# A transformer layer on one core: the first batch's key split reads and writes PSUM, and GpSimd adds epsilon to the variances

## The chip, the cores and the metric

The kernel runs on one core of one Trainium2 chip. The metric is the device time of one execution in microseconds; lower is better. All times are in microseconds (us) unless marked ns. The engines are TensorE (PE, with PEld for its weight loads), VectorE (DVE), ScalarE (ACT), GpSimd (POOL) and SyncE (SP), which issues most of the DMAs. A name such as L679 is a line of the kernel before.

## The reference

The input x is 8 batches of 512 tokens of 128 features. All is float32.

```python
x = x + attention(layernorm(x))
x = x + experts(layernorm(x))

def layernorm(x, eps=1e-05):
    m = mean(x, -1); v = var(x, -1)
    return (x - m) / sqrt(v + eps)

# attention: q, k, v = tlin(x); 16 heads of 8 features
#   tlin(x, w, s, b) = einsum("bsh,oh->bso", x, w) * s + b
#   softmax(q k^T / sqrt(8)) v, then tlin again
# experts: softmax over 10 gate logits, the two largest; those below 8 name real experts,
#   their weights are divided by their sum; 8 experts of 128 x 128 with a bias
```

## The kernel before

The program is one software pipeline over the 8 batches. It runs in *bodies*, numbered -2 to 9, of 64 *slots* each. In body b the attention of batch b is computed: in each slot TensorE makes one tile of transposed scores (L877, into one of three PSUM banks `a_bank`), whose exponential ScalarE takes (L613), and one tile of plain scores (L891, into one of four PSUM banks `d_bank`), whose row maximum VectorE takes (L679), 31 slots ahead of the exponentials. Every fourth slot or so comes a group of products with the values (L909, `pv_bank`). All else is placed into slots by tables: the first norm, queries and keys of batch b + 2, the output projection, second norm and gate of batch b - 1, the experts of batches b - 1 and b - 2. Each engine runs its list strictly in order and waits for the others by semaphores that count up.

Bodies -2 and -1 are the opening. There TensorE first issues warm-up matmuls on constants (L864, 40 at the start, 30 more into `pv_bank` ahead of the first scores). From slot 33 of body -1 on it makes score tiles for VectorE's maxima.

**The split of queries and keys.** Scores are made from bfloat16 parts: a float32 query or key is the sum of three bfloat16 parts in `qk_parts` (index n is 0 for queries, 1 for keys). ScalarE copies the projection from PSUM with scale and bias: for batch 0 once as bfloat16 (the first part, L595) and once as float32 into `qk_full` in SBUF (L599). `split_qk` (L327) then makes the second part, the rest, and from the rest the third part. For batch 0 GpSimd splits the queries and VectorE the keys (L809), at the same time, VectorE with the rest in `k_rest`; for the later batches GpSimd does both. Each part goes out by DMAs (L342) into `q_rows` and `k_rows`, from which TensorE takes its operands. The first scores wait for all twelve DMAs of the lower half: SyncE issues the queries' and two of the keys', ScalarE's queue the rest of the keys', and the last of these is the one of the keys' third part.

**The two norms.** VectorE makes statistics of the four token tiles (L647, L829), aggregates them to mean and variance (L653, L836), and adds 1e-5 to the four variances (L658, L840, one instruction of 128x4). GpSimd subtracts the mean (L464, L502), raises variance plus epsilon to the power -0.5 (L467, L505) and multiplies (L470, L509); TensorE transposes the product (L950, L980). For batch 0's first norm and the last batch's second norm VectorE subtracts and multiplies itself, and GpSimd only takes the power (L515, L553). The aggregate stands in slot 11 for the first norm and slot 19 for the second, the epsilon in the slot behind it; between them VectorE takes one row maximum. So bodies 0 to 5 hold an epsilon add of a first norm and bodies 1 to 8 one of a second norm; two more stand in the opening, 16 in all.

The semaphore `ln1` counts three steps of VectorE for each batch's first norm, `ln2` three for each second norm; `pool_ln1` and `ln2_centred` count two steps of GpSimd for each.

## Time and profile before

| | us |
|---|---|
| median of 3 runs | 488.47 |
| lowest and highest of them | 488.18, 488.79 |
| the profiled execution, device time | 488.75 |
| its span in the trace | 486.9 |
| TensorE busy | 457.1 (94%) |
| VectorE busy | 428.5 (88%) |
| ScalarE busy | 330.9 (68%) |
| GpSimd busy | 268.7 (55%) |

The busy times are sums over the span. TensorE's matmuls are pipelined, so its share is no measure of how near its peak it works. The chain that ended last is followed back from the last instruction, at each step to whatever released it; time off that chain costs nothing. The mean granted clock of TensorE over the span was 0.996 of full speed.

### The profile page before, as it was taken

What the parts mean: (1) busy time and instruction counts of PE and PEld (TensorE: products, weight loads), DVE (VectorE), ACT (ScalarE), POOL (GpSimd) and SP (SyncE); (2) the same over time, 40 slices, a digit from 0 to 9 for tenths busy, and PEclk for the clock granted to TensorE, in tenths of its full rate; (3) what the DMA queues carried; (4) which work ended last, traced back from release to release, by engine and by line L of the source; (5) the groups of instructions that cost most, each with busy time, mean ns of one, the idle gap of its engine ahead of it and who ended that gap; (6) DMA issues with size and microseconds to landing.
All of it is one profiled execution on the core that took longest, in us unless ns stands there. A gap on an engine that the chain in (4) does not pass through costs nothing.

```text
span 486.9 us, 8624 instructions
## 1 busy us (share of the span) xinstructions
PE 457.1 (94%) x2884; PEld 152.6 (31%) x2886; DVE 428.5 (88%) x922; ACT 330.9 (68%) x635; POOL 268.7 (55%) x412
## 2 busy tenths in 40 slices
PE   6899999999999999999999999999999999999895
PEld 5433222432223322332223322332223322322241
DVE  6799899989899899989999899989998999975257
ACT  2126898786786768687786768687786777777410
POOL 7849371345355665748755665748753346152554
PEclk9999999998999999999999999999999999999999
DMA  7302100210021001200021001200021000000001
GB/s 260 131 24 84 35 3 13 94 35 3 1 86 54 1 3 63 93 8 1 24 88 51 2 2 62 96 6 3 23 81 58 3 3 24 3 1 26 0 1 43
DMA packets 19499, 19.40 MB, mean 40 GB/s; under 512 B 3832, under 2 KB 17022, under 8 KB 19455
## 3 DMA queue, kind: packets, MB, share of 16 engines
q1 hardware_dynamic: 18654, 18.19, 11.2%
q10 hardware_dynamic: 800, 0.66, 0.4%
q8 instruction: 23, 0.38, 0.3%
q14 instruction: 22, 0.17, 0.1%
HBM read 3.23 MB, written 2.10 MB: 11 GB/s over the span
## 4 chain that ended last, share of the span: by engine, by line
PE 59%; DVE 30%; ACT 5%; issue 3%; POOL 1%; DMA 0%; POOLq 0%; DVEq 0%; ACTq 0%
DVE neg_max L679 21%; PE pv_bank L909 18%; PE a_bank L877 12%; PE d_bank L988 7%; PE d_bank L891 5%; PE a_bank L988 3%; ACT probs L613 3%; PE a_bank L955 3%; PE d_bank L984 2%; PE d_bank L975 1%; ACT xn_t L576 1%; PE d_bank L959 1%; PE d_bank L965 1%; PE d_bank L929 1%; DVE ctx_tok L699 1%
## 5 line engine op out<-in xcount | busy, mean ns | idle before, releaser
L679 DVE TENSOR_REDUCE neg_max<-d_bank 128x1 f32<-128x512 f32 x512 | 324.0, 680 | 21.2 <-PE d_bank L891 19.8
L613 ACT ACTIVATE probs<-a_bank 128x512 f32<-128x512 f32 x512 | 274.2, 595 | 69.9 <-PE a_bank L877 68.7
L891 PE MATMUL d_bank<-k_rows,q_rows 64*128 64x512 bf16 x512 | 163.6, 384 | 5.6 <-DVE neg_max L679 3.4
L877 PE MATMUL a_bank<-q_rows,k_rows 64*128 64x512 bf16 x512 | 158.1, 383 | 9.9 <-ACT probs L613 3.2
L909 PE MATMUL pv_bank<-probs,v_ones 128*32 128x512 f32 x1024 | 137.3, 608 | 0.8 <-ACT probs L613 0.7
L877 PEld LDWEIGHTS a_bank<-q_rows,k_rows 64*128 64x128 bf16 x512 | 36.5, 94 | 158.1 <-ACT probs L613 109.9
L454 POOL TENSOR_TENSOR max_parts<-neg_max,zeros 128x16 bf16<-128x16 f32 x32 | 7.0, 220 | 95.6 <-DVE neg_max L679 95.5
L489 POOL TENSOR_TENSOR sum<-prod 128x512 f32<-128x512 f32 x29 | 36.8, 1271 | 22.2 <-DVE prod L717 19.8
L891 PEld LDWEIGHTS d_bank<-k_rows,q_rows 64*128 64x128 bf16 x512 | 37.4, 93 | 28.7 <-DVE neg_max L679 24.6
L988 PE MATMUL d_bank<-w_exp,xn_t 128*128 128x512 f32 x78 | 43.0, 639 | 0.0
L717 DVE TENSOR_TENSOR prod<-d_bank,combine_w 128x512 f32<-128x512 f32 x35 | 23.9, 685 | 15.1 <-PE d_bank L988 14.7
L482 POOL TENSOR_TENSOR prod<-prod,combine_w 128x512 f32<-128x512 f32 (+1 forms) x22 | 23.7, 1078 | 22.1 <-DVE prod L717 17.9
L576 ACT COPY prod<-a_bank 128x512 f32<-128x512 f32 x23 | 13.5, 585 | 30.3 <-PE a_bank L988 30.3
L909 PEld LDWEIGHTS pv_bank<-probs,v_ones 128*32 128x32 f32 x1024 | 20.3, 108 | 41.6 <-issue 34.6
L576 ACT COPY xn_t<-a_bank 128x512 f32<-128x512 f32 x16 | 9.4, 589 | 28.1 <-PE a_bank L950 20.1
L988 PE MATMUL a_bank<-w_exp,xn_t 128*128 128x512 f32 x50 | 25.5, 594 | 0.0
L537 POOL CAST qk_parts<-qk_full 128x512 bf16<-128x512 f32 x14 | 8.5, 609 | 30.0 <-ACT qk_full L599 30.0
L492 POOL TENSOR_TENSOR sum<-sum 128x256 f32<-128x256 f32 x29 | 21.0, 725 | 2.3
L330 POOL TENSOR_TENSOR qk_parts<-qk_full,qk_parts 128x512 bf16<-128x512 f32 x15 | 17.4, 1157 | 3.3 <-ACT qk_full L599 2.2
L576 ACT COPY max_rows<-a_bank 16x512 bf16<-16x512 bf16 x32 | 17.9, 558 | 1.8 <-PE a_bank L946 1.8
L335 POOL TENSOR_TENSOR qk_parts<-qk_rest,qk_parts 128x512 bf16<-128x512 f32 x15 | 17.7, 1180 | 1.2
L332 POOL TENSOR_TENSOR qk_rest<-qk_full,qk_parts 128x512 f32<-128x512 f32 x15 | 17.3, 1154 | 0.0
(123 smaller groups left out, 487.0 us busy)
## 6 DMA issues: line engine op xcount, KB each, us to landing
q_rows<-qk_parts SPq DMA_DIRECT2D x96, 64.0 KB, 2.1
k_rows<-qk_parts SPq DMA_DIRECT2D x86, 64.0 KB, 2.1
x_all<-x SPq DMA_DIRECT2D x8, 256.0 KB, 6.2
layer_out<-y SPq DMA_DIRECT2D x8, 256.0 KB, 2.0
k_rows<-qk_parts ACTq DMA_DIRECT2D x10, 64.0 KB, 2.2
w_exp<-experts SPq DMA_DIRECT2D x1, 512.0 KB
q_rows<-max_rows SPq DMA_DIRECT2D x32, 16.0 KB
q_rows<-zero_rows SPq DMA_DIRECT2D x6, 64.0 KB
```

The source lines that it names most:

```text
L335: eng.tensor_tensor(qk_parts[:, n, 2, :], rest[:, :], qk_parts[:, n, 1, :], ALU.subtract).then_inc(qk_split[n], 1)
L482: pool.tensor_tensor(prod[:, t % 2, raw, :], prod[:, t % 2, raw, :], combine_w[:, b % 2, t, raw].unsqueeze(2).to_broadcast(four), ALU.mult ...
L489: pool.tensor_tensor(sum4[:, :, :], prod[:, t % 2, 0:4, :], prod[:, t % 2, 4:8, :], ALU.add)\
L492: pool.tensor_tensor(sum2[:, :, :], sum4[:, 0:2, :], sum4[:, 2:4, :], ALU.add).then_inc(mixed, 1)
L576: act.copy(to, of).then_inc(a_done, 1)
L613: act.activation(probs[:, a % NPROBS, :], a_tile("st", a)[:, :], ACT.Exp).then_inc(a_done, 1)
L679: V.reduce_max(neg_max[:, n % 2, t, c:c + 1], d_tile("s", u)[:, :], AX_X, negate=True)\
L717: V.tensor_tensor(prod_of(dve, b, name), bank[:, :].rearrange("p (e d) -> p e d", e=4), combine_w[:, b % 2, t, 4 * half:4 * half + 4].unsq ...
L877: T_.matmul(a_tile("st", a)[:, :], k_rows[b % 2][strip, pair, keys], q_rows[b % 2][strip, pair, :], start=True, stop=True).then_inc(a_fill ...
L891: T_.matmul(d_tile("s", u)[:, :], q_rows[b % 2][strip, pair, queries], k_rows[b % 2][strip, pair, :], start=True, stop=True).then_inc(d_fi ...
L909: last = T_.matmul(pv_bank[32 * c:32 * c + 32, :], v_ones[b % 2][:, at:at + 32], probs[:, (SLOTS * b + 4 * beat + c) % NPROBS, :], start=b ...
L988: last = T_.matmul(bank[:, :], xn2_t[:, b % 2, P * t:P * t + P], w_exp[:, 512 * half:512 * half + 512], start=False, stop=True)
```

## The change

It has two parts.

For batch 0's keys ScalarE writes the float32 copy back into the PSUM bank that it reads (an `a_bank`), not into `qk_full`. VectorE's split takes that bank as its full operand, and keeps the rest in the last `d_bank`, not in `k_rest`, which is gone. Each of the three instructions then has one operand in PSUM and one (`qk_parts`) in SBUF. The query split on GpSimd and all later splits stay as they are.

VectorE no longer adds epsilon: its 16 instructions are gone. GpSimd adds a constant tile `eps` to the variances instead, in each norm ahead of its subtraction, or ahead of its power where VectorE subtracts. `ln1` and `ln2` now count two steps for each batch, `pool_ln1` and `ln2_centred` three, and the power waits for the add. The tile `eps` is one more memset among GpSimd's first instructions, on which TensorE's warm-up waits.

```diff
-        def split_qk(eng, b, n, rest):
+        def split_qk(eng, b, n, full, rest):
 
             eng.wait_ge(qk_split[n], 4 * b + 1)
-            eng.tensor_tensor(qk_parts[:, n, 1, :], qk_full[:, n, :], qk_parts[:, n, 0, :],
-                              ALU.subtract).then_inc(qk_split[n], 1)
-            eng.tensor_tensor(rest[:, :], qk_full[:, n, :], qk_parts[:, n, 0, :],
-                              ALU.subtract).then_inc(qk_split[n], 1)
+            eng.tensor_tensor(qk_parts[:, n, 1, :], full, qk_parts[:, n, 0, :], ALU.subtract).then_inc(qk_split[n], 1)
+            eng.tensor_tensor(rest[:, :], full, qk_parts[:, n, 0, :], ALU.subtract).then_inc(qk_split[n], 1)
...
             pool.memset(neg_half[:, :], -0.5)
+            pool.memset(eps[:, :], EPS)
...
             def normalise(b):
                 cols = slice(QT * b, QT * b + QT)
-                pool.wait_ge(ln1, 3 * b + 2)
+                pool.wait_ge(ln1, 2 * b + 2)
+                pool.tensor_tensor(var_eps[:, cols], mean_var[:, cols, 1], eps[:, :], ALU.add).then_inc(pool_ln1, 1)
                 pool.tensor_tensor(x_centred[:, :, :], x_all[:, cols, :], per_token(mean_var[:, cols, 0]),
                                    ALU.subtract).then_inc(pool_ln1, 1)
-                pool.wait_ge(ln1, 3 * b + 3)
+                pool.wait_ge(pool_ln1, 3 * b)
...
             def normalise2(b):
-                pool.wait_ge(ln2, 3 * b + 2)
+                pool.wait_ge(ln2, 2 * b + 2)
+                pool.tensor_tensor(var_eps2[:, :], mean_var2[:, :, 1], eps[:, :], ALU.add).then_inc(ln2_centred, 1)
                 pool.tensor_tensor(x1_centred[:, :, :], x1[:, b % 2, :, :],
                                    per_token(mean_var2[:, :, 0]), ALU.subtract).then_inc(ln2_centred, 1)
-                pool.wait_ge(ln2, 3 * b + 3)
+                pool.wait_ge(ln2_centred, 3 * b + 1)
...
-            pool.wait_ge(ln1, 3)
+            pool.wait_ge(ln1, 2)
+            pool.tensor_tensor(var_eps[:, 0:QT], mean_var[:, 0:QT, 1], eps[:, :], ALU.add).then_inc(pool_ln1, 1)
+            pool.wait_ge(pool_ln1, 1)
             pool.tensor_tensor(rstd[:, 0:QT], var_eps[:, 0:QT], neg_half[:, :], ALU.pow).then_inc(pool_ln1, 1)
...
                         elif name == "norm2" and b == B - 1:
-                            pool.wait_ge(ln2, 3 * B)
+                            pool.wait_ge(ln2, 2 * B)
+                            pool.tensor_tensor(var_eps2[:, :], mean_var2[:, :, 1], eps[:, :], ALU.add)\
+                                .then_inc(ln2_centred, 1)
+                            pool.wait_ge(ln2_centred, 3 * B - 2)
                             pool.tensor_tensor(rstd2[:, :], var_eps2[:, :], neg_half[:, :], ALU.pow)\
...
-                    act.activation(qk_full[:, n, :], bank[:, :], ACT.Identity,
+                    whole = bank[:, :] if name == "k" and b == 0 else qk_full[:, n, :]
+                    act.activation(whole, bank[:, :], ACT.Identity,
...
-            def variance(b):
-                dve.wait_ge(ln1, 3 * b + 2)
-                V.tensor_scalar(var_eps[:, QT * b:QT * b + QT], mean_var[:, QT * b:QT * b + QT, 1], EPS, None, ALU.add)\
-                    .then_inc(ln1, 1)
...
-            split_qk(dve, 0, 1, k_rest)
+
+            split_qk(dve, 0, 1, a_tile("k", 0)[:, :], d_bank[ND - 1])
...
-                        if s == VAR2_AT:
-                            dve.wait_ge(ln2, 3 * b + 2)
-                            V.tensor_scalar(var_eps2[:, :], mean_var2[:, :, 1], EPS, None, ALU.add).then_inc(ln2, 1)
-                        if s == VAR2_AT and b == B - 1:
+                        if s == CENTRE2_AT and b == B - 1:
+                            dve.wait_ge(ln2, 2 * B)
                             V.tensor_tensor(x1_centred[:, :, :], x1[:, b % 2, :, :], per_token(mean_var2[:, :, 0]),
```

VectorE in the opening, from the statistics of batch 1 to the first row maxima, before:

```order
L647 BN_STATS stats<-x_all 128x6 x4
L653 BN_AGGR mean_var<-stats 128x2 x4
L658 TENSOR_SCALAR var_eps<-mean_var 128x4
L330 TENSOR_TENSOR qk_parts<-qk_full,qk_parts 128x512
L332 TENSOR_TENSOR k_rest<-qk_full,qk_parts 128x512
L335 TENSOR_TENSOR qk_parts<-k_rest,qk_parts 128x512
L688 SCALAR_TENSOR_TENSOR v_ones<-d_bank,vec_all 128x64x8
L679 TENSOR_REDUCE neg_max<-d_bank 128x1 x42
```

The same place in the changed kernel, whose line numbers are its own:

```order
L654 BN_STATS stats<-x_all 128x6 x4
L660 BN_AGGR mean_var<-stats 128x2 x4
L330 TENSOR_TENSOR qk_parts<-a_bank,qk_parts 128x512
L331 TENSOR_TENSOR d_bank<-a_bank,qk_parts 128x512
L333 TENSOR_TENSOR qk_parts<-d_bank,qk_parts 128x512
L690 SCALAR_TENSOR_TENSOR v_ones<-d_bank,vec_all 128x64x8
L681 TENSOR_REDUCE neg_max<-d_bank 128x1 x42
```

The epsilon add is gone from VectorE's list and the three split steps name PSUM banks; nothing else moved.

GpSimd at the same place, from the clearing of `q_rows` to batch 1's first norm, before:

```order
L512 MEMSET q_rows 128x2048
L515 TENSOR_TENSOR rstd<-var_eps,neg_half 128x4
L516 MEMSET q_rows 128x2048
L517 MEMSET k_rows 128x2048
L330 TENSOR_TENSOR qk_parts<-qk_full,qk_parts 128x512
L332 TENSOR_TENSOR qk_rest<-qk_full,qk_parts 128x512
L335 TENSOR_TENSOR qk_parts<-qk_rest,qk_parts 128x512
L464 TENSOR_TENSOR x_centred<-x_all,mean_var 128x512
L467 TENSOR_TENSOR rstd<-var_eps,neg_half 128x4
L470 TENSOR_TENSOR xn<-x_centred,rstd 128x512
```

And in the changed kernel:

```order
L513 MEMSET q_rows 128x2048
L516 TENSOR_TENSOR var_eps<-mean_var,eps 128x4
L518 TENSOR_TENSOR rstd<-var_eps,neg_half 128x4
L519 MEMSET q_rows 128x2048
L520 MEMSET k_rows 128x2048
L330 TENSOR_TENSOR qk_parts<-qk_full,qk_parts 128x512
L331 TENSOR_TENSOR qk_rest<-qk_full,qk_parts 128x512
L333 TENSOR_TENSOR qk_parts<-qk_rest,qk_parts 128x512
L463 TENSOR_TENSOR var_eps<-mean_var,eps 128x4
L464 TENSOR_TENSOR x_centred<-x_all,mean_var 128x512
L467 TENSOR_TENSOR rstd<-var_eps,neg_half 128x4
L470 TENSOR_TENSOR xn<-x_centred,rstd 128x512
```

An add of 128x4 stands ahead of the power of batch 0 and ahead of the subtraction of batch 1; the other 14 norms get theirs in the same way. The lists of TensorE and SyncE are the same in both kernels, and ScalarE's differs only in the tile that one instruction writes.

## Rows read from the trace of the kernel before

Lines of the kernel before; where a row names x4 or the like, that many instructions are merged.

**Rows 1.** The page: shares of the chain that ended last, by engine.

```profile
PE 59%; DVE 30%; ACT 5%; issue 3%; POOL 1%; DMA 0%; POOLq 0%; DVEq 0%; ACTq 0%
```

**Rows 2.** The chain of waits in order of time, opening: start us, us, what.

```profile
13.61 1.52 DVE qk_parts L330
...
18.17 2.02 DMA k_rows<-qk_parts
20.66 13.86 DVE neg_max L679 x23
```

**Rows 3.** Timeline, opening: start us, us, engine line op out<-in [idle before <-releaser].

```profile
14.66 1.48 POOL L335 TENSOR_TENSOR qk_parts<-qk_rest,qk_parts 128x512 bf16<-128x512 f32 x1
...
16.42 0.59 SPq L342 DMA_DIRECT2D q_rows<-qk_parts  x1
...
12.55 6.42 PE L864 MATMUL pv_bank<-warm_tile,identity_bf 128*128 128x512 bf16 x29
...
18.60 0.38 PE L864 MATMUL pv_bank<-warm_tile,identity_bf 128*128 128x512 bf16 x1
20.23 0.40 PE L891 MATMUL d_bank<-k_rows,q_rows 64*128 64x512 bf16 x2 [1.26 <-DMA k_rows<-qk_parts]
```

**Rows 4.** Timeline of VectorE and TensorE, first batch's norm.

```profile
6.71 0.69 DVE L670 TENSOR_TENSOR xn<-x_centred,rstd 128x512 f32<-128x512 f32 x1 [1.19 <-POOL rstd L515]
...
7.94 0.95 PE L950 MATMUL a_bank<-identity,xn 128*128 128x128 f32 x4
```

**Rows 5.** Instructions by tile, prod: durations in ns (min/median/max).

```profile
L717 DVE TENSOR_TENSOR prod<-d_bank,combine_w x35: 673/691/693, 126.0 to 471.1; 128x512 f32<-128x512 f32 x35
```

**Rows 6.** Instructions by tile, var_eps, the same columns.

```profile
L658 DVE TENSOR_SCALAR var_eps<-mean_var x8: 170/657/694, 4.8 to 310.5; 128x4 f32<-128x4 f32 x8
L840 DVE TENSOR_SCALAR var_eps<-mean_var x8: 170/653/658, 100.4 to 467.2; 128x4 f32<-128x4 f32 x8
```

**Rows 7.** Timeline of GpSimd and VectorE, second norm of body 2.

```profile
154.56 1.04 POOL L502 TENSOR_TENSOR x_centred<-x,mean_var 128x512 f32<-128x512 f32 x1 [2.59 <-DVE mean_var L836]
...
154.97 0.65 DVE L840 TENSOR_SCALAR var_eps<-mean_var 128x4 f32<-128x4 f32 x1
...
161.63 1.29 DVE L679 TENSOR_REDUCE neg_max<-d_bank 128x1 f32<-128x512 f32 x2 [1.23 <-PE d_bank L891]
```

**Rows 8.** The chain of waits in order of time, bodies 0 and 6.

```profile
48.01 0.69 DVE var_eps L658
...
374.34 0.57 DVE var_eps L840
```

**Rows 9.** Timeline of TensorE in bodies 0, 1 and 6.

```profile
49.35 0.39 PE L891 MATMUL d_bank<-k_rows,q_rows 64*128 64x512 bf16 x1 [0.47 <-DVE neg_max L679]
...
94.70 0.39 PE L877 MATMUL a_bank<-q_rows,k_rows 64*128 64x512 bf16 x1 [0.25 <-ACT probs L613]
...
375.08 0.38 PE L877 MATMUL a_bank<-q_rows,k_rows 64*128 64x512 bf16 x1
375.56 0.39 PE L891 MATMUL d_bank<-k_rows,q_rows 64*128 64x512 bf16 x1
```

**Rows 10.** The page, groups: x count | busy us, mean ns | idle before.

```profile
L454 POOL TENSOR_TENSOR max_parts<-neg_max,zeros 128x16 bf16<-128x16 f32 x32 | 7.0, 220 | 95.6 <-DVE neg_max L679 95.5
```

**Rows 11.** Timeline of GpSimd and TensorE, second norm of body 6.

```profile
376.08 1.04 POOL L509 TENSOR_TENSOR xn<-x_centred,rstd 128x512 f32<-128x512 f32 x1
...
378.01 0.66 PE L980 MATMUL a_bank<-identity,xn 128*128 128x128 f32 x4
```

**Rows 12.** Timeline of GpSimd and TensorE, second norm of the last batch.

```profile
468.76 1.02 POOL L553 TENSOR_TENSOR rstd<-var_eps,neg_half 128x4 f32<-128x4 f32 x1
...
470.72 0.63 PE L980 MATMUL a_bank<-identity,xn 128*128 128x128 f32 x4
```

**Rows 13.** Busy us by stretch: PE, PEld, DVE, ACT, POOL (instructions), then PEclk, DMA, GB/s.

```profile
112.00:118.00 6.00, 4.88 (x31) 1.59 (x29) 6.00 (x15) 4.65 (x12) 4.56 (x7) 0.99 0.02 4
118.00:121.30 3.30, 3.30 (x15) 0.44 (x13) 3.23 (x10) 1.19 (x2) 0.00 (x0) 0.50 0.02 5
```

More of the change, by code:

```diff
@@ L64 @@
 PV_AT = {1: 2, 0: 35}
-STATS_AT, AGGR_AT, VAR_AT = 10, 11, 12
-STATS2_AT, AGGR2_AT, VAR2_AT = 18, 19, 20
+STATS_AT, AGGR_AT = 10, 11
+STATS2_AT, AGGR2_AT, CENTRE2_AT = 18, 19, 20
 GATE_AT, GATE_EXP_AT = 33, 36
@@ L181, in build @@
         neg_half = sb("neg_half", [P, QT])
+        eps = sb("eps", [P, QT])
         table_warm = sb("table_warm", [P, QT])
@@ L197, in build @@
         qk_rest = sb("qk_rest", [P, S])
-        k_rest = sb("k_rest", [P, S])
         qk_parts = sb("qk_parts", [P, 2, 3, S], BF16)
@@ L518, in _ @@
             a_taken(pool, "q", 0)
-            split_qk(pool, 0, 0, qk_rest)
+            split_qk(pool, 0, 0, qk_full[:, 0, :], qk_rest)
             normalise(1)
@@ L537, in _ @@
                             pool.tensor_copy(qk_parts[:, n, 0, :], qk_full[:, n, :]).then_inc(qk_split[n], 1)
-                            split_qk(pool, b, n, qk_rest)
+                            split_qk(pool, b, n, qk_full[:, n, :], qk_rest)
                     if name in ("split1", "split2", "split3") and 0 <= body < B:
@@ L650, in aggregate @@
             def aggregate(b):
-                dve.wait_ge(ln1, 3 * b + 1)
+                dve.wait_ge(ln1, 2 * b + 1)
                 for t in range(QT * b, QT * b + QT):
@@ L664, in first_norm @@
                 aggregate(0)
-                variance(0)
+                dve.wait_ge(ln1, 2)
                 V.tensor_tensor(x_centred[:, :, :], x_all[:, 0:QT, :], per_token(mean_var[:, 0:QT, 0]),
@@ L668, in first_norm @@
                 dve.wait_ge(dve_centred, 1)
-                dve.wait_ge(pool_ln1, 1)
+                dve.wait_ge(pool_ln1, 2)
                 V.tensor_tensor(xn[:, :, :], x_centred[:, :, :], per_token(rstd[:, 0:QT]), ALU.mult)\
@@ L806, in _ @@
             aggregate(1)
-            variance(1)
             a_taken(dve, "k", 0)
-            split_qk(dve, 0, 1, k_rest)
+            split_qk(dve, 0, 1, a_tile("k", 0)[:, :], d_bank[ND - 1])
             for body in BODIES:
@@ L821, in _ @@
                             aggregate(b)
-                        if s == VAR_AT:
-                            variance(b)
                     b = body - 1
@@ L831, in _ @@
                         if s == AGGR2_AT:
-                            dve.wait_ge(ln2, 3 * b + 1)
+                            dve.wait_ge(ln2, 2 * b + 1)
                             if b > 0:
-                                dve.wait_ge(ln2_centred, 2 * b)
+                                dve.wait_ge(ln2_centred, 3 * b)
                             for t in range(QT):
@@ L837, in _ @@
                             last.then_inc(ln2, 1)
-                        if s == VAR2_AT:
-                            dve.wait_ge(ln2, 3 * b + 2)
-                            V.tensor_scalar(var_eps2[:, :], mean_var2[:, :, 1], EPS, None, ALU.add).then_inc(ln2, 1)
-                        if s == VAR2_AT and b == B - 1:
+                        if s == CENTRE2_AT and b == B - 1:
+                            dve.wait_ge(ln2, 2 * B)
                             V.tensor_tensor(x1_centred[:, :, :], x1[:, b % 2, :, :], per_token(mean_var2[:, :, 0]),
                                             ALU.subtract).then_inc(dve_centred, 1)
-                        if s == VAR2_AT + 1 and b == B - 1:
+                        if s == CENTRE2_AT + 1 and b == B - 1:
                             dve.wait_ge(dve_centred, 2)
-                            dve.wait_ge(ln2_centred, 2 * B)
+                            dve.wait_ge(ln2_centred, 3 * B)
                             V.tensor_tensor(xn2[:, :, :], x1_centred[:, :, :], per_token(rstd2[:, :]), ALU.mult)\
```

4 lines of the change are left out of this document (2 added, 2 removed).

## The prediction

> **What bounds the kernel now.** I read the page first, for the shares of the chain that ended last: TensorE holds 59% of it and VectorE 30% [rows 1]. Neither engine is the bound throughout, so an edit is worth something only where its own piece lies on that chain. I therefore read the chain in order of time through the opening, then looked up each variance add in it, and then the timelines of TensorE, VectorE and GpSimd around those places to see what is late next.
>
> In the opening the chain runs through VectorE's split of the first batch's keys. Its three instructions stand from 13.61 on, one behind the other, until the DMA of the third part starts at 18.17 (2.02 us), then the first score matmul, and from 20.66 the row maxima run without a gap for 13.86 us [rows 2]. TensorE's warm-up matmuls, which stand in its queue ahead of the scores, run from 12.55 and start for the last time at 18.60 (29 in the trace, so 0.216 apart), and the first score matmul at 20.23 has 1.26 us of idle time ahead of it, ended by that DMA [rows 3].
>
> **The key split.** The three instructions take 4.56 us on the chain, 1.52 each, as the first one's row says [rows 2]. The same form, 128x512 with both inputs in SBUF, took 0.69 us at 6.71, when GpSimd had no instruction that reads SBUF beside it [rows 4]. In the split GpSimd works on the queries, step for step beside VectorE; one of its steps stands at 14.66 with 1.48 us [rows 3]. VectorE's only difference to 6.71 is that company, so I read the extra 0.8 us of a step as waiting for GpSimd. The change gives each VectorE instruction one PSUM operand. The nearest row with one PSUM input is the expert product: 35 times, 673 to 693 ns, never longer, though GpSimd is at work beside many of them [rows 5]. I take 0.69 for each: 3 x 0.69 less some overlap is about 2.05 us from 13.61, so the split ends near 15.7 instead of 18.15. No row shows VectorE writing PSUM, or ScalarE writing it. The bounds for one step are 0.67 and 1.52. A faster one would gain nothing, as the next paragraph shows. I take 0.69, since what stretched the old ones is an SBUF input that is gone.
>
> What is late next: with the DMA issued near 15.9 the third key part lands near 17.9. The query's third part is issued by SyncE at 16.42 [rows 3] and by the same 2.0 us lands by 18.5, sooner if GpSimd's step shortens. TensorE's last warm-up starts at 18.60 and the next matmul can follow 0.22 later, at 18.82. So the warm-up becomes the bound and the first score starts 20.23 - 18.82 = 1.41 us sooner. A few hundredths go to the memset of eps that GpSimd now does ahead of TensorE's start: I take **-1.35**. The split may end as late as 16.75 before any of that is lost: 1.05 us per step. Behind it VectorE runs gapless, the rest of the opening waits for it, and so the shift carries over whole.
>
> The Trainium skill speaks against this half: "VectorE: DVE Perf Modes", Rules for kernel authors, advises copying PSUM to SBUF first if many operations follow. Three operations follow here; taken as "no faster than from SBUF" it would leave the opening as it is, which is rival 1.
>
> **The variance adds leave VectorE.** There are 16. Each takes 0.17 us where GpSimd is idle but 0.65 in the median [rows 6]. The one of body 2 at 154.97 shows why: GpSimd's centring began at 154.56 and ended at 155.60, the add began in between and ended at 155.62, with it [rows 7]. The add stands on VectorE's queue behind the aggregate that releases GpSimd, so this repeats in every body. But what it is worth depends on the place. In body 2 VectorE has caught up with TensorE before the next thing depends on it: ahead of 161.63 it sits idle for 1.23 us [rows 7]. The two adds of each of bodies 2 to 5 and the second one of body 1 follow this pattern and are worth 0; so are the two of the opening. Four adds lie on the chain: 0.69 at 48.01 in body 0, one of 0.57 in body 1, 0.57 at 374.34 in body 6, and one more like it in body 7 [rows 8]. For each I ask what TensorE could use.
> - Body 0: TensorE sat 0.47 idle at 49.35 for a row maximum [rows 9] and is then fed one tile at a time at VectorE's pace. I take -0.6 of 0.69.
> - Body 1: a matmul at 94.70 waits for ScalarE's exponentials, not for VectorE [rows 9]; little is left behind it. -0.2 of 0.57.
> - Body 6: matmuls of this kind follow each other at 0.22, yet 375.56 comes 0.48 after 375.08 [rows 9]; 0.26 there and 0.15 at the next one. -0.4, and the same in body 7.
>
> The bounds of each are 0 and its own price. Sum **-1.6**.
>
> **The adds arrive on GpSimd.** The nearest rows for a 128x4 add are the 128x16 one of the maxima's split, 220 ns [rows 10], and the 128x4 power of 1.02 [rows 12]. The bounds are 0 (an added instruction can't gain) and 1.02. I take 0.22, the row of an add, with more elements, and 0.07 for the wait of the power on it: 0.29. Who waits for it:
> - The first batch: the power feeds VectorE's product at 6.71, done 7.40 [rows 4]; TensorE's transposes come at 7.94, straight behind its warm-ups [rows 4]. Covered for up to 0.54.
> - Second norms of bodies 1 to 7: in body 6 the product ends at 376.08 + 1.04 = 377.12 and its transposes start at 378.01 [rows 11], so 0.89 of cover, 0.6 with the add, and still 0.2 when TensorE comes 0.4 sooner.
> - The last batch: GpSimd's power at 468.76 starts straight behind its queue, and TensorE's transposes at 470.72 come right after what it feeds [rows 12]. No cover: +0.29, less 0.08 because VectorE centres one instruction sooner. **+0.2**.
>
> The Trainium skill's "GPSIMD Engine Reference", section 3.1, measures a tensor add at 1.96 times VectorE's. Twice the 0.17 of an undisturbed add [rows 6] would be 0.34, and the sum by it 0.12 higher.
>
> **Sum.** -1.35 - 1.6 + 0.2 = -2.75. The profiled execution took 488.75, so 486.0; that run lies 0.28 above the median of 488.47. I name **485.9**.
>
> **Rivals.**
> 1. The split from PSUM is as slow as before (a write to PSUM costs what the contention did). For it: no row shows that write. Against it: the 35 products. -1.6 + 0.2 gives 487.35. 10%.
> 2. The opening gains, but in the bodies TensorE or ScalarE is late anyway and the four adds give nothing: -1.35 + 0.2 gives 487.6. For it: ScalarE's wait at 94.70. Against it: TensorE's idle time at 49.35. 12%. Both rivals together give about 488.9, 3%.
> 3. The clock. From 118 to 121.3 TensorE ran at 0.50, that is 1.2 instead of 2.4 GHz, after a stretch in which it was busy 4.88 of 6.00 us [rows 13]. VectorE was busy all the while, so undoing it is worth less than the 1.65 us that TensorE's own work would gain; I take 0.8. If it vanishes: 485.2, 7%. If the shifted program meets one more: 486.8, 6%.
> 4. Slower: the add on GpSimd costs what the power costs, 1.02. The path of each norm grows by 1.09. Against the 0.89 of cover that is 0.2 late in each of bodies 1 to 7 (1.4), the gains of bodies 6 and 7 are gone, the opening loses 0.55 and the last batch pays 1.0: -0.8 - 0.6 - 0.2 + 1.4 + 1.0 = +0.8, so 489.55. It decides from an add of about 0.93. Against it: 220 ns for four times the elements. 4%.
>
> **How the numbers follow.** The forecast has 58%; its own range is 485.2 to 486.8. Taking in rivals 1 to 3 leaves about 2 in 10 outside 484.8 to 487.7. A measurement of this kernel can tell some 0.2%, or 1.0 us, from no change. Faster by more than that: the forecast, both clock cases, most of rival 1 and half of rival 2, 0.82. Same: 0.13. Slower: the upper part of rival 4 and a little for the unforeseen, 0.05.
>
> **What would show it.** In the new profile: three VectorE split steps of 0.7 us, the first score matmul near 18.9 with no idle time ahead of it, GpSimd adds of about 0.2 us, no variance add on VectorE, and TensorE's transposes of the first norm in body 0 some 2 us earlier. Wrong would be: split steps over 1.05 us; a score matmul that still waits for a DMA; TensorE waiting at the transposes of a second norm in bodies 1 to 7; or a stretch at 1.2 GHz that was not there.

## The result and the profile after

The changed kernel takes 483.85 us (median of 4 executions, 483.10 to 484.56) against 488.49 (4 executions, 488.18 to 488.79) for the kernel before. The ratio is 0.9905 with a 95% interval of 0.9883 to 0.9926. It is 2.05 us faster than the 485.9 forecast and lies outside the range of 484.8 to 487.7. The profiled execution took 483.10 with a span of 481.3, against 488.75 and 486.9 before: 5.6 less.

The page of the changed kernel, its row of the clock and the chain's shares, answers to [rows 1]. In its lines L889 is what was L891, L875 what was L877, L681 what was L679.

```profile
PEclk9999999999999999999999999999999999999998
...
PE 69%; DVE 19%; ACT 6%; issue 3%; POOL 2%; POOLq 0%; DVEq 0%; ACTq 0%
```

The chain moved from VectorE (30% before, 19% now) to TensorE (59%, now 69%). Such a share says where the chain runs, not what was gained: the 11% are over 50 us, and 5.6 were gained. Nor does it speak of more bodies than the prediction named. Between 40 and 100 us the chain held 40 us of VectorE before and holds none now, in the opening and behind 350 us it lost 5 and 9, and between 100 and 350 it holds about 65 in both. The half-speed stretch of [rows 13] isn't in this execution.

The timeline of the opening, VectorE, GpSimd, TensorE and SyncE, answers to [rows 2 to 4]:

```profile
12.90 0.69 DVE L330 TENSOR_TENSOR qk_parts<-a_bank,qk_parts 128x512 bf16<-128x512 f32 x1 [0.81 <-ACT a_bank L606]
13.51 0.69 DVE L331 TENSOR_TENSOR d_bank<-a_bank,qk_parts 128x512 f32<-128x512 f32 x1
14.24 0.69 DVE L333 TENSOR_TENSOR qk_parts<-d_bank,qk_parts 128x512 bf16<-128x512 f32 x1
...
13.98 1.16 POOL L333 TENSOR_TENSOR qk_parts<-qk_rest,qk_parts 128x512 bf16<-128x512 f32 x1
...
7.61 0.60 PE L948 MATMUL a_bank<-identity,xn 128*128 128x128 f32 x4
...
18.23 0.40 PE L889 MATMUL d_bank<-k_rows,q_rows 64*128 64x512 bf16 x2
```

The three steps take 0.69 each, writing to PSUM included. GpSimd's step beside them shortened as well, from 1.48 to 1.16. The first score matmul has no idle time ahead of it: it starts when the warm-up matmuls end. The steps, the missing wait and the shorter GpSimd step are as forecast; the score matmul itself stands at 18.23 and not near 18.9, because the warm-up before it ran faster. The first norm's transposes, 0.95 for four before [rows 4], take 0.60 here, of which more below.

GpSimd's adds of the second norm, by tile (durations in ns, min/median/max, then the first and last start), and the last batch on the timeline, which answers to [rows 12]:

```profile
L502 POOL TENSOR_TENSOR var_eps<-mean_var,eps x7: 201/201/202, 97.3 to 420.4; 128x4 f32<-128x4 f32 x7
```

```profile
462.79 0.20 POOL L556 TENSOR_TENSOR var_eps<-mean_var,eps 128x4 f32<-128x4 f32 x1
463.13 1.02 POOL L559 TENSOR_TENSOR rstd<-var_eps,neg_half 128x4 f32<-128x4 f32 x1
...
465.09 0.63 PE L978 MATMUL a_bank<-identity,xn 128*128 128x128 f32 x4 [0.39 <-DVE xn L845]
```

**Where the time went.** The same copy by ScalarE, looked up in both traces, tells how far ahead the changed kernel is at that place. Before:

```profile
8.92 0.58 ACT L576 COPY xn_t<-a_bank 128x512 f32<-128x512 f32 x1 [5.04 <-PE a_bank L950]
24.81 0.58 ACT L576 COPY xn_t<-a_bank 128x512 f32<-128x512 f32 x1 [11.24 <-PE a_bank L950]
...
111.51 0.59 ACT L572 COPY ctx_raw<-pv_bank 128x512 f32<-128x512 f32 x1
136.26 0.58 ACT L572 COPY ctx_raw<-pv_bank 128x512 f32<-128x512 f32 x1
...
471.38 0.58 ACT L576 COPY xn_t<-a_bank 128x512 f32<-128x512 f32 x1 [7.97 <-PE a_bank L980]
```

and after:

```profile
8.25 0.59 ACT L582 COPY xn_t<-a_bank 128x512 f32<-128x512 f32 x1 [4.34 <-PE a_bank L948]
22.81 0.58 ACT L582 COPY xn_t<-a_bank 128x512 f32<-128x512 f32 x1 [9.94 <-PE a_bank L948]
...
108.47 0.59 ACT L578 COPY ctx_raw<-pv_bank 128x512 f32<-128x512 f32 x1
132.17 0.58 ACT L578 COPY ctx_raw<-pv_bank 128x512 f32<-128x512 f32 x1
...
465.75 0.58 ACT L582 COPY xn_t<-a_bank 128x512 f32<-128x512 f32 x1 [8.25 <-PE a_bank L978]
```

The lead is 0.67, 2.00, 3.04, 4.09 and 5.63 us. With more of these copies between them, and the same rows of a second profiled execution of the changed kernel (after_again, below), the difference splits up so:

| place | forecast | after | after_again |
|---|---|---|---|
| up to the first copy of xn_t (8.92) | 0 | -0.67 | +0.16 |
| rest of the opening | -1.35 | -1.33 | -1.33 |
| body 0 | -0.6 | -0.61 | -0.60 |
| body 1, first add | -0.2 | -0.07 | -0.07 |
| body 1, second add | 0 | -0.36 | -0.36 |
| body 1, 111.5 to 136.3 | 0 | -1.05 | -0.27 |
| bodies 2 to 5 | 0 | -0.67 | -0.58 |
| bodies 6 and 7 | -0.8 | -1.15 | -1.11 |
| last batch | +0.2 | +0.28 | +0.29 |
| sum | -2.75 | -5.63 | -3.87 |

Two rows of it, the first and the sixth, differ between two executions of one kernel. The others repeat within 0.1 and add up to -3.9 (after) or -3.8 (after_again). The leads are differences of starts rounded to 0.01, so a row can be off by 0.02.

### The profile page after: what moved, and what is told of

It reads as the page before. It is cut to its first block, busy times and chain, and to the rows that moved or that the text cites. A ratio compares the mean times of both kernels' runs of the same rounds, so it can differ in the third digit from the quotient of the medians.

```text
span 481.3 us, 8625 instructions
## 1 busy us (share of the span) xinstructions
PE 453.1 (94%) x2884; PEld 151.8 (32%) x2886; DVE 418.3 (87%) x906; ACT 330.4 (69%) x635; POOL 269.5 (56%) x429
## 4 chain that ended last, share of the span: by engine, by line
PE 69%; DVE 19%; ACT 6%; issue 3%; POOL 2%; POOLq 0%; DVEq 0%; ACTq 0%
PE pv_bank L907 22%; PE a_bank L875 15%; DVE neg_max L681 13%; PE d_bank L986 7%; PE d_bank L889 6%; ACT probs L620 4%; PE a_bank L986 3%; PE a_bank L953 3%; PE d_bank L957 2%; PE d_bank L982 2%; PE d_bank L973 2%; PE pv_bank L862 1%; PE d_bank L963 1%; ACT xn_t L582 1%; PE a_bank L967 1%
## 5 line engine op out<-in xcount | busy, mean ns | idle before, releaser
L681 DVE TENSOR_REDUCE neg_max<-d_bank 128x1 f32<-128x512 f32 x512 | 322.8, 679 | 23.8 <-PE d_bank L889 22.5
L875 PE MATMUL a_bank<-q_rows,k_rows 64*128 64x512 bf16 x512 | 157.3, 382 | 9.9 <-ACT probs L620 3.2
L889 PE MATMUL d_bank<-k_rows,q_rows 64*128 64x512 bf16 x512 | 162.1, 382 | 3.7 <-DVE neg_max L681 3.0
L875 PEld LDWEIGHTS a_bank<-q_rows,k_rows 64*128 64x128 bf16 x512 | 36.5, 93 | 158.0 <-ACT probs L620 111.2
L889 PEld LDWEIGHTS d_bank<-k_rows,q_rows 64*128 64x128 bf16 x512 | 37.4, 93 | 23.5 <-DVE neg_max L681 21.1
```

What stands on the lines that cost most here:

```text
L681: V.reduce_max(neg_max[:, n % 2, t, c:c + 1], d_tile("s", u)[:, :], AX_X, negate=True)\
L875: T_.matmul(a_tile("st", a)[:, :], k_rows[b % 2][strip, pair, keys], q_rows[b % 2][strip, pair, :], start=True, stop=True).then_inc(a_fill ...
L889: T_.matmul(d_tile("s", u)[:, :], q_rows[b % 2][strip, pair, queries], k_rows[b % 2][strip, pair, :], start=True, stop=True).then_inc(d_fi ...
```

## Experiments

Two theories stood against each other at each half. For the adds: that VectorE waits where GpSimd holds something both need, and gets it back at TensorE; or that an instruction less on VectorE is what counts. For the split: that company, not the memory, cost 0.8 a step. And the two rows that vary had to be set apart. All gains by place below are leads over the kernel before's own trace, found as above.

**The kernels again, and the halves alone.** before_again and after_again are the two kernels unchanged. In split_only the adds are VectorE's as before; in eps_only the split is as before (its edit against the changed kernel):

```diff
-                    whole = bank[:, :] if name == "k" and b == 0 else qk_full[:, n, :]
-                    act.activation(whole, bank[:, :], ACT.Identity,
+                    act.activation(qk_full[:, n, :], bank[:, :], ACT.Identity,
...
-            split_qk(dve, 0, 1, a_tile("k", 0)[:, :], d_bank[ND - 1])
+            split_qk(dve, 0, 1, qk_full[:, 1, :], k_rest)
```

> The kernel before, once more, to see what of its profile comes back. If the half-clock stretch at 118 to 121.3 and the slow start of the first warm-up (transposes at 7.94, 0.95 us) belong to the kernel, they stand here again. If they are chance of one execution, one of them is gone or elsewhere, and the first score matmul stands up to 0.7 us earlier than 20.23.

> The changed kernel once more. Its four times stood at 483.10, 483.15, 484.55 and 484.56. Theory: the 1.4 us between the two groups is one half-clock stretch of TensorE, present in some executions only; the times fall into the same two groups again, with a lower mean clock where the time is longer. Rival: the spread is noise, and the times fill the gap.

> The key split from PSUM alone; the variance adds stay on VectorE. Theory (three parts that add up: opening, bodies, clock): the first score matmul follows the warm-up without a wait, -1.35 us there, nothing else changes, so about 487.1; up to 0.7 less if the clock comes up sooner in the opening, and 1.0 to 1.4 less if the half-clock stretch of body 1 goes with the shift alone. Rival (the stretch goes only if the variance adds go too): 487.1 with the stretch at half clock still there.

> The variance adds on GpSimd alone; the key split stays in SBUF on both sides. Theory, from the changed kernel's trace: body 0 -0.6, body 1 -0.4, bodies 2 to 5 -0.17 each, bodies 6 and 7 -0.58 each, last batch +0.28, together -2.6, so about 485.9, and 1.0 to 1.4 less in executions without the half-clock stretch. Rival, my forecast's own terms: -1.4, so about 487.1.

| kernel | median us (lowest to highest, executions) | ratio, 95% |
|---|---|---|
| before, beside these | 489.17 (488.35 to 489.90, 17) | |
| before_again | 488.33 (1) | |
| split_only | 487.13 (486.65 to 489.50, 12) | 0.9968 (0.9955 to 0.9981) |
| eps_only | 485.88 (485.67 to 486.41, 5) | 0.9939 (0.9927 to 0.9951) |
| after_again | 484.75 (483.91 to 484.89, 4) | 0.9909 (0.9896 to 0.9922) |

The medians don't add up: 2.04 and 3.29 us below 489.17 are 5.3, where both together are 4.4, and the clock (next) moves each median by about that much. By place the halves do add up. split_only gains 1.34 in the opening and nothing from any add. eps_only gains nothing in the opening behind its first copy of xn_t (it loses 0.16 there), and in the bodies it has -0.61, -0.07, -0.36, -0.17 in each of 2 to 5, -0.54 and -0.56, and loses 0.29 at the last batch: the adds' rows of the table, reproduced without the split. Its 2.5 and the 1.34 make the 3.8 to 3.9 of both. The chain's shares side with this: VectorE has 20% in eps_only and 29% in split_only. TensorE's first scores, on the timeline of split_only and on that of eps_only, show the opening's part:

```profile
18.86 0.40 PE L892 MATMUL d_bank<-k_rows,q_rows 64*128 64x512 bf16 x2
```

```profile
19.74 0.40 PE L889 MATMUL d_bank<-k_rows,q_rows 64*128 64x512 bf16 x2 [1.42 <-DMA k_rows<-qk_parts]
```

Now the clock, by stretch (PE, PEld, DVE, ACT, POOL busy, then the granted clock), of after_again and then of after:

```profile
115.00:118.40 3.40, 3.40 (x16) 0.81 (x14) 3.37 (x11) 1.09 (x2) 0.00 (x0) 0.50 0.02 7
118.40:122.00 3.60, 3.60 (x32) 0.75 (x30) 3.52 (x11) 2.59 (x5) 0.62 (x3) 1.00 0.00 0
```

```profile
115.00:118.40 3.40, 3.29 (x25) 0.72 (x25) 3.37 (x11) 2.13 (x4) 0.00 (x0) 1.00 0.02 5
```

One kernel, two executions: TensorE at 1.2 GHz for a stretch in one, at 2.4 GHz at the same place in the other. The stretch of [rows 13] is in before_again, split_only and eps_only too, always over by 122. Its absence in after is the 1.05 of the table; after_again has it at another point of the work, where it cost 0.27 less than before's. Rival 3 had this at 7% and priced it at 0.8. The times of after_again, one of 483.91 and three from 484.64 to 484.89, don't fall into quite the same two groups as the first four: the stretch isn't the only thing that varies.

The table's first row is the other one. The 40 warm-up matmuls and the four transposes behind them are identical work in all kernels; in after they took 4.04 and 0.60, in after_again 4.45 and 1.06:

```profile
3.73 4.04 PE L862 MATMUL a_bank<-identity_bf 128*128 128x128 bf16 x40 [3.73 <-POOL zero_rows L431]
```

```profile
3.74 4.45 PE L862 MATMUL a_bank<-identity_bf 128*128 128x128 bf16 x40 [3.74 <-POOL zero_rows L431]
7.98 1.06 PE L948 MATMUL a_bank<-identity,xn 128*128 128x128 f32 x4
```

So TensorE comes up to its full pace at another point of the opening from one execution to the next, and the first copy of xn_t at 8.25 or 9.08 follows. (The kernel before varies too: in before_again that copy stood 0.27 sooner than in before.) The clock's column reads 1.00 in both here, because the trace holds no entry of the granted clock before its first one at full speed. That first entry stands at 7.19 us in after and at 9.17 in after_again. In after the warm-up matmuls follow each other at 0.107 us until then and at 0.056 from then on; in after_again all 40 keep 0.107. The Trainium skill's "TensorE: Matmul & The Clock Gate", Part 1, says that the transition at a kernel's start moves by 0.5 us either way between runs. The two copies, 0.83 apart, would fit that; the two entries, 1.98 apart, don't, and the measurement decides.

**What stretched the split.** rest_sbuf is the changed kernel with the second step's result in SBUF, so that only the third step has two SBUF inputs. keys_first is eps_only with GpSimd made to wait until VectorE's split is done:

```diff
# rest_sbuf
-            split_qk(dve, 0, 1, a_tile("k", 0)[:, :], d_bank[ND - 1])
+            split_qk(dve, 0, 1, a_tile("k", 0)[:, :], k_rest)
# keys_first
+            pool.wait_ge(qk_split[1], 4)
             split_qk(pool, 0, 0, qk_full[:, 0, :], qk_rest)
```

> The changed kernel with one operand put back: VectorE reads the whole keys from PSUM but keeps the rest in SBUF. Theory (a step is long only when both its inputs lie in SBUF while GpSimd works): the first two steps stay at 0.69 us, the third, whose inputs are then both in SBUF, goes back to about 1.4, beside GpSimd's third step or its first centring. The split ends 0.7 later, near 15.6, which is still ahead of the warm-up's end, so the time stays that of the changed kernel, 484.75 within 0.3. Rival (writing the rest to PSUM matters): the second step changes too.

> The keys' split wholly in SBUF as before the change, but GpSimd starts the queries' split only when it is done; the adds are on GpSimd. Theory (contention of two SBUF inputs with GpSimd's reads): the three steps take 0.69 us each and end near 15.0 to 15.7 although nothing of them is in PSUM, and GpSimd's three take 1.15 each but end near 19, so that the first scores wait for the queries' third part, near 21. Rival (SBUF operands are slower for this form): the steps stay at 1.4 to 1.6.

The timeline of rest_sbuf, VectorE and GpSimd, then of keys_first, VectorE's first and third step:

```profile
14.22 1.46 DVE L334 TENSOR_TENSOR qk_parts<-k_rest,qk_parts 128x512 bf16<-128x512 f32 x1
...
13.98 1.15 POOL L334 TENSOR_TENSOR qk_parts<-qk_rest,qk_parts 128x512 bf16<-128x512 f32 x1
15.10 0.65 POOL L464 TENSOR_TENSOR var_eps<-mean_var,eps 128x4 f32<-128x4 f32 x1
```

```profile
13.74 0.69 DVE L331 TENSOR_TENSOR qk_parts<-qk_full,qk_parts 128x512 bf16<-128x512 f32 x1 [1.91 <-ACT qk_full L607]
...
15.06 0.69 DVE L334 TENSOR_TENSOR qk_parts<-k_rest,qk_parts 128x512 bf16<-128x512 f32 x1
```

The company is what costs. In rest_sbuf the one step with two SBUF inputs waits for GpSimd's step to end (13.98 + 1.15 = 15.13) and takes 1.46; then GpSimd's 0.20 add waits in its turn and takes 0.65. In keys_first all three steps read and write SBUF only and take 0.68 to 0.69. The Trainium skill's "SBUF — State Buffer", Who interferes with whom, says that a VectorE instruction with two SBUF inputs contends with a GpSimd one that reads SBUF and that whoever comes second waits for the whole of the other; these rows agree, in both directions. rest_sbuf took 483.31 (483.11 to 483.56, 4 executions), ratio 0.9884 (0.9872 to 0.9897): its split ends at 15.7 instead of 14.9 and the opening is as long, since the warm-up bounds it. That is 1.1 below what was expected of it, 484.75 within 0.3, and its profiled execution has no half-speed stretch in body 1. keys_first took 490.90 in its one execution. The queries' third part, now last, lands at 21.7, and behind that wait the granted clock was 0.50 from 22.5 to 32.7 us; the first two copies of xn_t tell that the opening lost 4.56 us in all.

**What stretched the adds.** add_alone keeps all adds on VectorE, but GpSimd's centring waits for the add, so that the two never overlap there:

```diff
-                pool.wait_ge(ln2, 3 * b + 2)
+                pool.wait_ge(ln2, 3 * b + 3)
...
-                pool.wait_ge(ln2, 3 * b + 3)
```

(against the kernel before; its split is as changed, and the first norm has the same edit), and four_adds is the changed kernel with three more adds of the same size, whose results nobody reads, ahead of each of GpSimd's sixteen:

```diff
+                for i in range(3):
+                    pool.tensor_tensor(junk[:, i, :], variances, eps[:, :], ALU.add)
                 pool.tensor_tensor(var_eps[:, cols], mean_var[:, cols, 1], eps[:, :], ALU.add).then_inc(pool_ln1, 1)
```

> The key split from PSUM; the variance adds stay on VectorE, but GpSimd's centring waits for them, so that no GpSimd instruction can run beside them. Theory (the add costs its 0.65 us only by waiting for GpSimd's instruction): each add takes 0.17 us, VectorE is freed of about 0.48 of the 0.57, and the places that the change freed are freed nearly as far: body 0 -0.5, body 1 -0.3, bodies 2 to 5 -0.15 each, bodies 6 and 7 -0.48 each, last batch 0: about 2.3 us below the version with the split alone, near 484.8. Rival (the add is dear in itself on VectorE): 0.65 us each as before, and no gain, near 487.1.

> The changed kernel with three more 128x4 adds on GpSimd ahead of each add, whose results nothing reads. Each should take 0.15 to 0.2 us. Theory (each norm has cover for 0.6 us beyond the one add, less where TensorE now comes sooner, and the last batch has none): last batch +0.5, bodies 6 and 7 up to +0.3 each, bodies 1 to 5 nothing, opening up to +0.4 where the product of the first norm comes after the warm-up; together +0.8 to +1.5. Rival (the norms have no cover at all): +0.5 in each of bodies 1 to 7, +4 in all.

VectorE's adds in add_alone by tile, and the add of body 0 there with GpSimd's instruction beside it on the timeline:

```profile
L657 DVE TENSOR_SCALAR var_eps<-mean_var x8: 156/160/696, 4.7 to 306.8; 128x4 f32<-128x4 f32 x8
L839 DVE TENSOR_SCALAR var_eps<-mean_var x8: 153/158/170, 98.6 to 462.4; 128x4 f32<-128x4 f32 x8
```

```profile
46.30 0.70 DVE L657 TENSOR_SCALAR var_eps<-mean_var 128x4 f32<-128x4 f32 x1
...
44.85 2.12 POOL L442 TENSOR_TENSOR eb_parts<-prod,eb_parts 1x1024 bf16<-1x1024 f32 x1
```

The median falls from 0.65 [rows 6] to 0.16 with the add still VectorE's. By place it gains much as the changed kernel does: body 1 -0.08 and -0.35, -0.17 in each of bodies 2 to 5, -0.44 and -0.45 in bodies 6 and 7. What was worth having was mostly the wait; in bodies 6 and 7 the add itself, still there with its 0.16, is the 0.13 that is missing to 0.57. The add has only one input in SBUF, so the two inputs of the split's steps aren't needed for such a wait; what it is in the add that waits for GpSimd, no run here varies. Body 0 is the exception that fits: there the add meets another GpSimd instruction, which ends at 46.97 as the add does (47.00), takes 0.70 again, and body 0 gains 0.00 where 0.5 had been expected. add_alone took 484.80 (484.01 to 487.37, 6 executions), ratio 0.9921 (0.9902 to 0.9939).

four_adds took 486.36 (485.68 to 487.31, 4 executions), ratio 0.9942 (0.9927 to 0.9958), with 48 more adds of some 0.2 us, 0.15 apart. The cover ahead of the transposes in bodies 1 to 7 hides their 0.45 us a norm nearly whole (bodies 6 and 7 gain 0.47 each instead of 0.57, the others as much as the changed kernel); the last batch, without cover, pays all of it:

```profile
467.68 0.63 PE L987 MATMUL a_bank<-identity,xn 128*128 128x128 f32 x4 [0.86 <-DVE xn L854]
```

Its loss there is 0.74 against 0.29. So rival 4's mechanism exists, but four adds in a norm show only 0.1 of it in bodies 6 and 7. These places explain some 0.7 us; the median is 1.6 above after_again's. Behind the transposes the profiled execution (487.31) loses another 1.6: the granted clock was 0.50 from 470.4 to 473.8 us, a stretch that after and after_again don't have. Two of the four executions have a mean clock of 0.991, these at 486.92 and 487.31, and two 0.994, at 485.68 and 485.81. That the late transposes bring the second stretch on is likely, not shown.

**The last batch, the warm-up and the clock.** last_dve puts the last add back on VectorE; last_warm28 also takes two of the 30 warm-up matmuls away; busy_body1 is the changed kernel with six score products of body 1 issued twice, into the same tile; best3 is all three.

```diff
# last_dve
+                            V.tensor_scalar(var_eps2[:, :], mean_var2[:, :, 1], EPS, None, ALU.add).then_inc(ln2, 1)
...
-                            pool.tensor_tensor(var_eps2[:, :], mean_var2[:, :, 1], eps[:, :], ALU.add)\
-                                .then_inc(ln2_centred, 1)
# last_warm28
-WARM_LOADS, WARM_MAXIMA, WARM_SLOTS = 30, 2, 5
+WARM_LOADS, WARM_MAXIMA, WARM_SLOTS = 28, 2, 5
# busy_body1
+                if u - SLOTS - LEAD in (38, 39, 40, 41, 42, 44):
+                    T_.matmul(d_tile("s", u)[:, :], q_rows[b % 2][strip, pair, queries], k_rows[b % 2][strip, pair, :],
+                              start=True, stop=True)
```

> The changed kernel, with the epsilon add of the last batch's second norm back on VectorE; the other fifteen adds stay on GpSimd. Theory (the lock of VectorE and GpSimd taxes an add on VectorE only where GpSimd is inside an operation of its own, and nothing of GpSimd's runs there in the last batch): VectorE's add takes its free price of 0.15 to 0.16 where GpSimd's took 0.20, and the step over to GpSimd goes away with it, so the last batch gives back its loss of 0.29 and the span is 0.25 to 0.3 shorter than the changed kernel's with the same clock. Rival (the loss in the last batch is from elsewhere, the order of VectorE's work there): the last piece between the copy of the last context and the end stays as it is, 0.0. Every earlier place as in the changed kernel. The clock's stretch at half speed in body 1 may be there or not, which is 0.8 to 1.3.

> The kernel last_dve with 28 warm-up loads for each of the opening's warm-up slots' group instead of 30. Theory (in the changed kernel the opening ends with TensorE's warm-up at 18.2, the third part of the queries lands earlier, near 17.6): two loads less are 0.4 less warm-up, and all starts behind it 0.3 to 0.45 earlier than in last_dve. Rival (the queries' third part bounds it just as late, or the clock comes up later by the missing work): the first score starts within 0.1 of last_dve's and waits for a DMA in front of it, or it starts earlier but at half clock; then 0.0 or slower by up to 1.

> The changed kernel with six score products of body 1 issued twice, into the same tile, in the light stretch of TensorE at 111 to 117 us ahead of the place at which the granted clock falls in the records of four of the kernels; the results are the same. Cost of the added work itself: 6 x 0.22 = 1.3 of TensorE's time where it is idle for more than that, so 0 to 0.3. Theory (the half-clock stretch follows from too little work of TensorE in the light stretch, and comes or stays away by small shifts): the granted clock holds at 2.4 GHz in body 1 in the profile, the mean clock of every run is 0.997, the spread of the times goes, and the median is 483.1 to 483.9. Rival (the stretch has another cause, or moves to a later light stretch): it is still there in some runs, clocks of 0.993 to 0.995 beside 0.997, median 484.4 to 485.0.

> The last add on VectorE, 28 warm-up loads, and the six doubled score products of body 1. Theory (the three are independent): 0.28 + 0.4 below busy_body1, 482.4 to 483.2, with no half-clock stretch. Rival (shifting the opening by 0.4 moves the clock's fall elsewhere, or the doubled work costs more than it saves): 483.5 to 485.

| kernel | median us (lowest to highest, 4 executions each) | ratio, 95% | mean granted clock of each execution |
|---|---|---|---|
| before, beside these | 488.55 (488.32 to 489.70, 7 executions) | | |
| last_dve | 483.85 (483.07 to 484.21) | 0.9898 (0.9881 to 0.9914) | 0.998 0.997 0.995 0.994 |
| last_warm28 | 484.27 (484.08 to 484.46) | 0.9909 (0.9894 to 0.9923) | 0.994 0.994 0.994 0.995 |
| busy_body1 | 483.50 (483.16 to 483.97) | 0.9894 (0.9879 to 0.9908) | 0.997 0.997 0.998 0.999 |
| best3 | 482.61 (482.51 to 483.24) | 0.9878 (0.9861 to 0.9896) | 0.998 0.997 0.999 0.998 |

last_dve, end of the trace, VectorE and TensorE:

```profile
462.05 0.17 DVE L837 TENSOR_SCALAR var_eps<-mean_var 128x4 f32<-128x4 f32 x1
...
465.57 0.63 PE L976 MATMUL a_bank<-identity,xn 128*128 128x128 f32 x4
```

The add costs 0.17 there and the 0.39 of idle time ahead of the transposes is gone: the last batch loses 0.02 where it lost 0.28. In this one place the add belonged on VectorE. GpSimd isn't idle there, but VectorE's add falls between two of its instructions (one ends at 462.05, the next starts at 462.12), and GpSimd's own queue is what the power waits for, so that an add on it counts in full.

Two warm-up matmuls less bring the first scores forward. The timeline of busy_body1 and of best3, in which the first copy of xn_t stands at the same 8.44:

```profile
18.42 0.40 PE L892 MATMUL d_bank<-k_rows,q_rows 64*128 64x512 bf16 x2
```

```profile
18.00 0.40 PE L890 MATMUL d_bank<-k_rows,q_rows 64*128 64x512 bf16 x2
```

From the first copy of xn_t on, last_warm28 and best3 gain 1.76 in the opening where the changed kernel gains 1.33, so 0.43 more, two matmuls' worth: the warm-up was the bound, as the prediction had it. The median of last_warm28 doesn't show it: all four of its executions have the lower mean clock, and its profile has the half-speed stretch.

As to that stretch: the changed kernel, after_again, last_dve and last_warm28 do the same work in body 1, and 11 of their 16 executions have a mean clock of 0.995 or less. With the doubled products none of 8 has (0.997 to 0.999); of the 8 of last_dve and last_warm28, run beside them, 6 have. The mean is an indirect sign, as the fall at the end of the kernel counts in it too, but the four profiled executions among the 16 agree: 0.994 twice with the stretch, 0.997 and 0.998 without. In busy_body1 the doubled products stand between 108.97 and 114.85. The window with the last two of them, the same one of after_again ahead of its fall, and that of after, which has no fall:

```profile
112.00:115.00 3.00, 2.39 (x12) 1.01 (x12) 3.00 (x9) 1.89 (x5) 1.89 (x2) 1.00 0.03 8
```

```profile
112.00:115.00 3.00, 1.96 (x8) 0.65 (x9) 3.00 (x8) 2.45 (x6) 2.54 (x3) 1.00 0.02 5
```

```profile
112.00:115.00 3.00, 2.18 (x11) 0.89 (x10) 3.00 (x9) 1.65 (x5) 1.69 (x2) 1.00 0.03 8
```

TensorE is busy 2.39 of the 3.00 us in the first, 1.96 in the second and 2.18 in the third. Over the whole of 108 to 115 us it is busy 6.39 in busy_body1 and best3, and 5.88 in after_again as in after: the work there doesn't tell the execution with the fall from the one without. The doubled work cost nothing that can be seen (the lead grows by 1.04 between 111.5 and 136.3, as in after, where it is 1.05). best3 is the fastest kernel of the study, 5.9 us under the one before, and within its four executions the spread is 0.7. That it beats the changed kernel is likely and not certain: the two intervals of the ratio overlap. That more work of TensorE keeps the clock up in body 1 is supported by 8 executions of 8 against 5 of 16, but not shown: rest_sbuf, with body 1 as in the changed kernel, had 0.997 in all four of its executions, and what decides is open.

## Why the prediction was wrong

These steps held, the last of them roughly. **The split**: 0.69 a step, from the expert products' rows, and company as the cause; -1.33 came for -1.35, with the warm-up as the new bound. Rival 1, and with it the warning drawn from the Trainium skill's "VectorE: DVE Perf Modes", Rules for kernel authors (whose row leaves the choice between the PSUM source and a copy), didn't happen: three steps with a PSUM input took 0.69 each, as long as alone from SBUF and less than half of what they took beside GpSimd. **Body 0**: -0.61 for -0.6. **The add on GpSimd**: 0.20 for 0.22, and covered in bodies 1 to 7. It is 1.2 times VectorE's undisturbed 0.17; the 1.96 of the Trainium skill's "GPSIMD Engine Reference", section 3.1, doesn't hold for so small an operation. **The last batch**: +0.28 for +0.2; VectorE's earlier centring, for which 0.08 was taken off, gave nothing, since it ends at 461.98 and the product that needs it still waits 2.27 us for GpSimd's power.

The step that failed is "The two adds of each of bodies 2 to 5 and the second one of body 1 follow this pattern and are worth 0". The prediction put this term at 0, and it was worth 0.67 and 0.36. The first adds of bodies 2 to 5 did give 0; the second ones did not. The evidence read for it was VectorE's 1.23 us of idle time at 161.63, some 6 us behind the add. But TensorE had already lost time, 2 us behind it. The chain of waits of the kernel before (start, length, engine, tile and line), body 1 and body 2:

```profile
102.07 0.22 PE a_bank L877 x2
102.29 0.35 PE d_bank L891
...
156.87 0.21 PE a_bank L877 x2
157.09 0.17 PE d_bank L891
```

and of the changed kernel, the same two places:

```profile
99.39 0.22 PE a_bank L875 x2
99.61 0.00 PE d_bank L889
...
152.78 0.21 PE a_bank L875 x2
152.99 0.00 PE d_bank L889
```

The pieces of 0.35 and 0.17 look like work of TensorE, so the chain gives them to it, but they are its wait for a bank that VectorE frees late. In the trace before, that matmul of L891 starts 0.37 behind the L891 ahead of it in body 2 (at 156.50) and 0.56 in body 1 (at 101.70); in the changed kernel it is 0.22 and 0.21. The differences, 0.15 and 0.35, are nearly all that was gained there. Before:

```profile
101.70 0.59 PE L877 MATMUL a_bank<-q_rows,k_rows 64*128 64x512 bf16 x2
102.26 0.39 PE L891 MATMUL d_bank<-k_rows,q_rows 64*128 64x512 bf16 x1
...
156.50 0.59 PE L877 MATMUL a_bank<-q_rows,k_rows 64*128 64x512 bf16 x2
156.87 0.39 PE L891 MATMUL d_bank<-k_rows,q_rows 64*128 64x512 bf16 x1
```

Time that TensorE, nearly always on the chain, has lost doesn't come back when VectorE later sits idle. In bodies 2 to 5 one of the two adds does this, the second norm's. eps_only and add_alone repeat the amounts.

Three terms were mis-sized. Bodies 6 and 7 gave 0.57 and 0.58 for 0.4 each, which is the whole length of the chain's own piece [rows 8]; the two gaps of TensorE that the term was made of were not all of it. Body 1's first add gave 0.07 for 0.2, though its piece lies on the chain of the kernel before too:

```profile
92.74 0.57 DVE var_eps L658
```

What took the rest of it is open. The last batch is the third.

All these misses together are 3.9 - 2.75 = 1.15 of the 2.05: 0.67 + 0.36 for the failed step, 0.35 for bodies 6 and 7, less 0.13 and 0.08, which went the other way. Another 0.15 lies in the number that was named: 488.49 - 2.75 is 485.74, not 485.9. The clock is the rest: net of it the changed kernel would stand at 488.5 - 3.9 = 484.6, and its median is 483.85, halfway between two executions near 483.1 and two near 484.55. The profiled one, 483.10, has no half-speed stretch in body 1 and the earlier rise of the clock in the opening, worth 0.78 and 0.83 against after_again. That 483.15 had the same and the other two the stretch is inferred from their times and mean clocks (0.996 against 0.995). Rival 3 had named the mechanism but gave it 7% and treated it as a thing that either kernel has or has not, where it is a thing that an execution has; the rise in the opening it didn't name. The range was too narrow on the low side for both reasons.

## What to carry to other kernels

When an instruction that is cheap alone shows a median four times its minimum, look for the engine beside it and price the wait at the bounding engine, directly behind the instruction: compare the pitch of its matmuls there with their undisturbed pitch, and distrust pieces of the chain that are longer than it. Idle time that comes later on the stretched engine doesn't show that nothing was lost. A move to GpSimd or an operand in PSUM paid here mainly because it took a wait away, and where there was none, in the last batch, the move cost 0.28.

## What the runs showed that was not expected

- A half-speed stretch of TensorE of 3.4 us comes in some executions of a kernel and not in others, and costs 0.8 (after_again) to 1.35 us (split_only), by where in the work it falls. The bodies are otherwise repeatable within some hundredths, so this and the next point are the two large sources of spread seen in the traces.
- TensorE reaches its full pace in the opening at another time in each execution: the first entry of full speed stood at 7.19 and 9.17 us in two executions of the changed kernel, the first copy of xn_t at 8.25 and 9.08, and all behind it moves along.
- Two longer waits of TensorE were followed by a further stretch at 0.50: 10.2 us of it in keys_first, from 0.8 us behind the start of its first score, ahead of which TensorE had been idle for 2.61 us, and 3.4 us in the last batch of four_adds. Each was seen in one profiled execution.
- GpSimd waits for VectorE too: its 0.20 add took 0.65 beside a VectorE step with two SBUF inputs.
- Writing float32 to PSUM cost VectorE nothing over SBUF (0.69 for 128x512), with the input in PSUM as well.
